# One step of a pipelined attention loop: two feature projections placed earlier in the orders of TensorE and ScalarE

## The chip, the cores and the metric

The kernel runs on one core of a Trainium2 chip. Its engines work side by side from instruction streams of their own and meet at semaphores: TensorE (PE in the rows, PEld for its weight loads), VectorE (DVE), ScalarE (ACT), GpSimd (POOL) and SyncE (SP), which issues most DMAs. The metric is the device time of one execution in microseconds; lower is better.

## The reference

A small language-model tower is computed for 32 sequences of 256 tokens: an encoding of the token positions, a linear-attention block, and a block of soft-routed experts. Cut to the attention block, where the change lies:

```python
qkv = (x @ W_qkv).reshape(b, n, 3, H, DH)          # H = 12 heads of DH = 16
q_p, k_p = _phi(q, random_features), _phi(k, random_features)
#   _phi(t) = exp(t . rf^T - 0.5 |t|^2) / sqrt(64)   64 random features
kv = einsum('bhnm,bhnd->bhmd', k_p, v)
out = einsum('bhnm,bhmd->bhnd', q_p, kv)
normalizer = einsum('bhnm,bhm->bhn', q_p, k_p.sum(axis=2))[..., None]
x_attn = (out / (normalizer + 1e-6)) @ W_proj + b_proj
y = layernorm(x + x_attn) * gamma + beta
```

## The kernel before

The kernel has four parts that follow each other: `encode` (the token encoding, about the first 75 us), `attend` (lines 473 to 1134), `experts` and `combine`. The first half of `attend` is a loop over NI = 16 steps of two sequences each. The steps are pipelined by hand: in pass n of the loop TensorE does the feature work of step n (called A in the code) and the output work of step m = n - 1 (called B). The loop has 17 passes, the first without B and the last without A. The second half of `attend` computes the gates of the experts and their slots and follows the loop.

TensorE's pieces of one step, each a small function:

- QK(n,c), line 611: the q and k projections of one third c of the heads, 4 matmuls of 256 columns (8 instructions in the trace) that use half the rows of the array each, into banks 0 and 1. It waits for the Square of the third before.
- V(n), line 600: the v projection into banks 4 and 5. It waits until ScalarE has copied KV of the step before out of these banks (`kv_ev`).
- Q(n,c), line 620: the query features of third c out of the squared projections `fs`, into banks 2 and 3. It waits for its Square (`f_sq`) and for the Exp of the Q before.
- K(n,c), line 634: the key features of third c into banks 4 and 5. It waits for the Square and for the Exp of the K before (`k_exp`); K(n,0) waits for the copy of V.
- KV(n), line 645: keys times values into banks 4 and 5, after the last key Exp.
- KVT(m), line 656: transposes of KV into banks 6 and 7, after VectorE has read the projected output of two steps back there (`y_g`).
- OUT(m), line 662: the denominators of both sequences into banks 0 and 1, then the outputs into banks 6 and 7.
- PROJ(m,b), line 681: the output projection of sequence b into bank 6 + b, after VectorE has divided its output (`o_ev`).

ScalarE's pieces: `sq_(n,c)` (line 952, the Square of a projection, banks 0 and 1 into `fs[c]`), `q_` and `k_` (lines 959 and 965, the Exps of Q and K), `va_` (line 972, the copy of V), `kvT_` (line 980, the copy of KV), `kvo_` (line 987, half of the transposed KV) and `den_` (line 994, the denominators out of banks 0 and 1). QK(n,2) waits for both `den_` copies of step n - 1, as it writes the banks in which the denominators lie:

```python
        def QK(n, c):
            if NC_ * n + c:
                pe.wait_ge(f_sq, NC_ * n + c)
            if c == 2 and n:
                pe.wait_ge(o_den, 2 * n)
```

VectorE does the other half of the transposed KV (line 548), two reciprocals of the denominators (line 842), each with the product that divides the output (line 847), then for each sequence the residual, statistics and scaling of the projected output (lines 855 to 871), and the next residual of the step before that (lines 818 to 834). GpSimd takes the powers and normalizes for the experts. SyncE stores one residual tile per step.

The order of the pieces is written out by hand, once for TensorE (lines 685 to 710) and once for ScalarE (lines 996 to 1015). The engines take their instructions in that order.

Of the kernel before, what the change touches and what calls it, by code (L numbers as in the profile page):

```python
# [22 lines left out]
NI = NB // 2  # L23
# [449 lines left out]
def attend(nc, ctx, sem, sb, bank, g):  # L473
# [80 lines left out]
    def both_slots(b):  # L554
        return pair[2 + b][:, :].rearrange("p (u n) -> p u n", u=2)[:, :, 0:2 * XW]
# [36 lines left out]
    def _(pe):  # L592
        mm, tr = nc.tensor.matmul, nc.tensor.transpose

        def V(n):
            if n:
                pe.wait_ge(kv_ev, n)
            for b in two:
                for r in two:
                    ins = mm(bank[4 + r][:, b * D:(b + 1) * D], eT[64 * r:64 * r + 64, 2 * n + b, :],  # L600
                             wv[64 * r:64 * r + 64, :], start=True, stop=True)
            ins.then_inc(v_mm, 1)
# [6 lines that stand above are left out]
            for a in two:  # L609
                for r in two:  # L610
                    ins = mm(bank[r][:, a * S:(a + 1) * S], wqk[64 * r:64 * r + 64, c, a, :],  # L611
                             eT[64 * r:64 * r + 64, 2 * n:2 * n + 2, :], start=True, stop=True)
            ins.then_inc(qk_mm, 1)
# [10 lines left out]
        def K(n, c):  # L624
            pe.wait_ge(f_sq, NC_ * n + c + 1)
            if c:
                pe.wait_ge(k_exp, NC_ * n + c)
            else:
                pe.wait_ge(v_ev, n + 1)
            for r in two:  # L630
                for b in two:
                    for j in two:
                        t = 2 * r + b
                        ins = mm(bank[4 + j][:, t * P:(t + 1) * P], fs[c][64 * j:64 * j + 64, r, 1, b * P:(b + 1) * P],  # L634
                                 rfs[64 * j:64 * j + 64, :, :].rearrange("p h m -> p (h m)"), start=True, stop=True)
            ins.then_inc(k_mm, 1)
# [40 lines left out]
        def PROJ(m, b):  # L677
            pe.wait_ge(o_ev, 2 * m + b + 1)
            for r in two:
                for c in two:  # L680
                    ins = mm(bank[6 + b][:, r * D:(r + 1) * D], xaT[0:F + c, b, c, r * P:(r + 1) * P], wp[c][:, :],
                             start=c == 0, stop=c == 1)
            ins.then_inc(pj_mm, 1)

        pe.wait_ge(s_init, INIT)
        for n in range(NI + 1):
            m, A, B = n - 1, n < NI, n > 0
            if A:
                QK(n, 0)
                V(n)  # L690
                Q(n, 0)
                QK(n, 1)
            if B:
                KVT(m)
            if A:
                K(n, 0)
                Q(n, 1)
            if B:
                OUT(m)
            if A:  # L700
                K(n, 1)
                QK(n, 2)
                Q(n, 2)
                K(n, 2)
            if B:
                PROJ(m, 0)
            if A:
                KV(n)
            if B:
                PROJ(m, 1)  # L710
# [232 lines left out]
    @block.scalar  # L943
    def _(act):
        f = nc.scalar.activation

        def sq_(n, c):
            act.wait_ge(qk_mm, NC_ * n + c + 1)
            if n:
                act.wait_ge(q_mm, NC_ * (n - 1) + c + 1)  # L950
                act.wait_ge(k_mm, NC_ * (n - 1) + c + 1)
            f(fs[c][:, :, :, :].rearrange("p r a n -> p (r a n)"), pair[0][:, :], ACT.Square,  # L952
              bias=cst[:, C_SHIFT:C_SHIFT + 1]).then_inc(f_sq, 1)

        def q_(n, c):
            act.wait_ge(q_mm, NC_ * n + c + 1)
            if n >= 2:
                act.wait_ge(o_mm, 2 * (n - 2) + 2)
            f(qp[n % 2][:, c, :, :, :, :].rearrange("p g r b n -> p (g r b n)"), pair[1][:, :], ACT.Exp).then_inc(q_exp, 1)

        def k_(n, c):
            act.wait_ge(k_mm, NC_ * n + c + 1)
            if n:
                act.wait_ge(kv_mm, n)
            f(kp[:, :, 4 * c:4 * c + 4, :].rearrange("p t (g h) m -> p g t (h m)", g=2),  # L965
              pair[2][:, :].rearrange("p (g t n) -> p g t n", g=2, t=4), ACT.Exp).then_inc(k_exp, 1)

        def va_(n):
            act.wait_ge(v_mm, n + 1)
            if n:  # L970
                act.wait_ge(kv_mm, n)
            f(va[:, :, :, :, 0:3 * DH].rearrange("p r b t d -> p r (b t) d"),
              pair[2][:, :].rearrange("p (r x) -> p r x", r=R)[:, :, 0:2 * D].rearrange("p r (t d) -> p r t d", d=3 * DH),
              ACT.Copy).then_inc(v_ev, 1)

        def kvT_(n):
            act.wait_ge(kv_mm, n + 1)
            if n:
                act.wait_ge(kt_mm, n)
            f(kvT[:, :, :], pair[2][:, :].rearrange("p (b x) -> p b x", b=2)[:, :, 0:KT], ACT.Copy,  # L980
              scale=KV_SCALE).then_inc(kv_ev, 1)

        def kvo_(m):
            act.wait_ge(kt_mm, m + 1)
            if m:
                act.wait_ge(o_mm, 2 * m)
            kv_heads(lambda out, src: f(out, src, ACT.Copy), 0).then_inc(kt_a, 1)

        def den_(m):
            for b in two:  # L990
                act.wait_ge(d_mm, 2 * m + b + 1)
                if m:
                    act.wait_ge(o_rcp, 2 * (m - 1) + b + 1)
                f(den[:, b, :], bank[b][0:F, :], ACT.Identity, bias=cst[0:F, C_EPS:C_EPS + 1]).then_inc(o_den, 1)  # L994

        for n in range(NI + 1):
            m, A, B = n - 1, n < NI, n > 0
            if A:
                sq_(n, 0)
                va_(n)  # L1000
                q_(n, 0)
                sq_(n, 1)
            if B:
                kvo_(m)
            if A:
                k_(n, 0)
                q_(n, 1)
            if B:
                den_(m)
            if A:  # L1010
                k_(n, 1)
                sq_(n, 2)
                q_(n, 2)
                k_(n, 2)
                kvT_(n)

        def xnT_(i):
            act.wait_ge(t_mm, i + 1)
            if i == 0:
                act.wait_ge(q_mm, NC_ * NI)  # L1020
                act.wait_ge(k_mm, NC_ * NI)
            if i >= 2:
                act.wait_ge(l_mm, i - 1)
                act.wait_ge(lT_mm, i - 1)
            f(xnT[i % 2], pair[0][0:F, :], ACT.Copy).then_inc(t_ev, 1)

        def comb(i):
            act.wait_ge(cT_mm, i + 1)
            if i >= 2:
                act.wait_ge(s_cT[i % 2], 16 * (i // 2))  # L1030
            f(cT[i % 2][:, :, :].rearrange("p b s -> p (b s)"), bank[2], ACT.Exp).then_inc(c_exp, 1)

        def disp(i):
            act.wait_ge(dT_mm, i + 1)
            if i >= 2:
                act.wait_ge(sl_mm, 2 * (i - 2) + 2)
            f(dT[i % 2][:, :, :].rearrange("p t n -> p (t n)"), bank[3], ACT.Exp).then_inc(d_exp, 1)

        def copy_(i):
            act.wait_ge(sl_mm, 2 * i + 2)  # L1040
            if i >= 2:
                act.wait_ge(sl_y, 2 * (i - 2) + 1)
            f(cp[0][i % 2].rearrange("p (u t) n -> p u (t n)", u=2), both_slots(0), ACT.Copy).then_inc(sl_cp[0], 1)

        def ss_(i, b):
            act.wait_ge(sl_cp[b], i + 1)
            if i:
                act.wait_ge(sl_r, 2 * (i - 1) + b + 1)
            for q in range(GQ):
                ins = f(sqj[GQ * b + q], cp[b][i % 2][:, q, :], ACT.Square, scale=float(D ** -0.5), accum_out=ssq[:, b, q:q + 1])  # L1050
            ins.then_inc(sl_sq, 1)

        xnT_(0)
        xnT_(1)
        comb(0)
        disp(0)
        for i in range(NI):
            if i + 2 < NI:
                xnT_(i + 2)
            if i + 1 < NI:  # L1060
                comb(i + 1)
            copy_(i)
            if i + 1 < NI:
                disp(i + 1)
            ss_(i, 0)
            ss_(i, 1)
# [1029 lines left out]
```

## Time and profile before

| | us |
|---|---|
| Median of 3 runs | 1501.61 |
| Lowest and highest run | 1494.65, 1502.1 |
| The profiled execution | 1495.54 |
| Its span, first to last instruction | 1493.8 |
| TensorE busy | 1309.4 |
| VectorE busy | 923.9 |
| ScalarE busy | 736.3 |
| GpSimd busy | 477.2 |

The profile is of one execution. Its own time is its span plus 1.7 us around it. A busy time of TensorE is modelled at the ends of matmuls, so spacings from start to start are the surer numbers. A row of the timeline merges instructions of one line that follow each other: start, length, engine, line, what is written and read, and in brackets the idle time of the engine ahead of it with what ended it.

### The profile page before, as it was taken

The numbers are of one execution on the slowest core, as the hardware profiler recorded it, in microseconds if no ns is written. First come the engines' busy times: TensorE is split into PE (matmuls) and PEld (weight loads), VectorE is DVE, ScalarE is ACT, GpSimd is POOL, SyncE is SP. The second block draws the span as 40 slices with busy tenths as digits, with TensorE's granted clock in tenths as the row PEclk, the third lists the DMA queues.
The fourth block names the chain that finished last, engine by engine and source line by source line (L and its number), as shares of the span: only waits on it lengthen the run. The fifth ranks groups of instructions, "written<-read, shape, count | busy, mean of one in ns | idle before, by whom it ended". The sixth has DMA issues, their size and how long they took to land. (4 is left out here: it accounts for less than half of the span.)

```text
span 1493.8 us, 27486 instructions
## 1 busy us (share of the span) xinstructions
PE 1309.4 (88%) x9688; PEld 1084.4 (73%) x9688; DVE 923.9 (62%) x1864; ACT 736.3 (49%) x1536; POOL 477.2 (32%) x391
## 2 busy tenths in 40 slices
PE   4389999999979997799999999999999999998734
PEld 2256666666657766689888888888898898897633
DVE  7627677667778875755556647556565575562234
ACT  5365556555527773564554545544646446453100
POOL 2603344344442222342242332332523323322100
PEclk9999999999999998899999999999999999999977
DMA  2000000000014553152633633625436326237797
GB/s 40 0 1 23 12 22 22 23 12 23 22 50 127 160 159 117 32 140 74 177 93 86 180 84 84 187 74 140 133 84 182 87 73 193 84 102 214 223 293 257
DMA packets 168746, 152.76 MB, mean 102 GB/s; under 512 B 26897, under 2 KB 163186, under 8 KB 168658
## 3 DMA queue, kind: packets, MB, share of 16 engines
q1 hardware_dynamic: 164306, 145.30, 33.6%
q10 hardware_dynamic: 4352, 6.29, 1.1%
q8 instruction: 54, 0.88, 0.3%
q14 instruction: 34, 0.28, 0.1%
HBM read 94.93 MB, written 41.94 MB: 92 GB/s over the span
## 5 line engine op out<-in xcount | busy, mean ns | idle before, releaser
L1953 POOL TENSOR_TENSOR x_w1l<-x_w1r,x_w1h 128x1024 fp32r<-128x1024 f32 x64 | 152.5, 2383 | 245.0 <-ACT x_w1h L1828 245.0
L1899 ACT ACTIVATE x_gl<-pair,x_b1T 128x512 f32<-128x512 f32 x128 | 88.0, 687 | 234.1 <-PE pair L1572 233.9
L1752 DVE SCALAR_TENSOR_TENSOR x_av<-pair,x_b1T,x_gl 128x512 f32<-128x512 f32 x128 | 96.0, 750 | 152.0 <-ACT x_gl L1899 151.4
L1588 PE MATMUL pair<-x_w2r,x_av 128*128 128x192 f32 x1024 | 177.9, 327 | 6.9 <-DVE x_av L1752 6.3
L1588 PEld LDWEIGHTS pair<-x_w2r,x_av 128*128 128x128 f32 x1024 | 166.6, 190 | 9.5 <-DVE x_av L1752 8.0
L1568 PE MATMUL pair<-x_sAh,x_w1h 128*128 128x512 f32 x256 | 111.0, 434 | 10.0 <-POOL x_w1l L1953 7.3
L842 DVE RECIPROCAL a_rden<-a_den 96x512 f32<-96x512 f32 x32 | 107.0, 3344 | 2.7 <-ACT a_den L994 2.7
L1569 PE MATMUL pair<-x_sAl,x_w1h 128*128 128x512 f32 x256 | 100.7, 393 | 0.0
L1570 PE MATMUL pair<-x_sAh,x_w1l 128*128 128x512 f32 x256 | 100.5, 393 | 0.0
L1571 PE MATMUL pair<-x_sB,x_w1h 128*128 128x512 f32 x256 | 100.5, 392 | 0.0
L1572 PE MATMUL pair<-x_sB,x_w1l 128*128 128x512 f32 x256 | 100.3, 392 | 0.0
L620 PE MATMUL pair<-a_fs,rfs 64*128 64x512 f32 x192 | 52.9, 628 | 29.8 <-ACT a_fs L952 29.8
L1652 DVE TENSOR_REDUCE arena<-arena 128x128 f32<-128x512 f32 x64 | 67.3, 1095 | 12.8 <-ACT arena L1832 12.6
L1530 PE MATMUL pair<-arena 128*128 128x128 f32 x512 | 67.7, 282 | 7.4 <-ACT arena L1876 7.4
L1530 PEld LDWEIGHTS pair<-arena 128*128 128x128 f32 x512 | 63.3, 195 | 10.7 <-ACT arena L1876 9.8
L1982 POOL TENSOR_TENSOR x_exd<-x_exd,x_rzi 128x512 f32<-128x512 f32 x32 | 33.3, 1040 | 114.1 <-DVE x_rzi L1723 114.1
L952 ACT ACTIVATE a_fs<-pair,cst 128x1024 f32<-128x1024 f32 x48 | 53.3, 1110 | 30.5 <-PE pair L611 30.5
L1828 ACT ACTIVATE x_w1h<-x_w1r 128x1024 fp32r<-128x1024 f32 x64 | 67.2, 1049 | 0.0
L965 ACT ACTIVATE arena<-pair 128x1024 f32<-128x1024 f32 x48 | 49.0, 1022 | 33.3 <-PE pair L634 31.9
L1491 PE MATMUL pair<-arena 128*128 128x128 f32 x512 | 64.4, 280 | 0.8 <-issue 0.8
L1108 POOL TENSOR_SCALAR a_xc<-a_h,a_mv,a_f 128x192 f32<-128x192 f32 x64 | 63.6, 1007 | 1.7
L1491 PEld LDWEIGHTS pair<-arena 128*128 128x128 f32 x512 | 61.8, 196 | 2.3 <-issue 1.6
(239 smaller groups left out, 3101.7 us busy)
## 6 DMA issues: line engine op xcount, KB each, us to landing
x_w1r<-in_L_ffn_w SPq DMA_DIRECT2D x64, 256.0 KB, 3.1
x_w1r<-in_L_ffn_w SPq DMA_DIRECT2D x128, 128.0 KB, 3.0
yn_d<-a_qp SPq DMA_DIRECT2D x16, 768.0 KB, 3.3
x_w2r<-in_L_ffn_w SPq DMA_DIRECT2D x32, 384.0 KB, 3.3
x_oS<-x_os SPq DMA_DIRECT2D x128, 96.0 KB, 2.2
c_o2b<-o_d SPq DMA_DIRECT2D x16, 768.0 KB, 9.8
arena<-yn_d SPq DMA_DIRECT2D x14, 768.0 KB, 7.5
h_d<-a_h SPq DMA_DIRECT2D x16, 384.0 KB, 2.5
```

The lines of the kernel that those rows point to most:

```text
L842: v.reciprocal(rden[:, b, :], den[:, b, :]).then_inc(o_rcp, 1)
L1491: ins = mm(bank[5][:, j * P:(j + 1) * P], ykT[:, c, t * P:(t + 1) * P], seT[:, c, t, :], start=c == 0, stop=c == 1)
L1530: ins = mm(bank[slots2_bank(k, i)][:, j * P:(j + 1) * P], yk[:, 4 * q + j, c * P:(c + 1) * P], dm[:, 4 * q + j, :], start=True, stop=True)
L1568: mm(out, wh[:, 0, c, cols], sAh[:, e, :], start=True, stop=False)
L1569: mm(out, wh[:, 0, c, cols], sAl[:, e, :], start=False, stop=False)
L1570: mm(out, wl[:, 0, c, cols], sAh[:, e, :], start=False, stop=False)
L1571: mm(out, wh[:, 1, c, cols], sB[:, e, :], start=False, stop=False)
L1572: ins = mm(out, wl[:, 1, c, cols], sB[:, e, :], start=False, stop=True)
L1588: ins = mm(out, av[:, (NHC * e + h) % (NHC + 2), cols], w2r[e % 2][:, h, :], start=h == 0, stop=h == NHC - 1)
L1752: v.scalar_tensor_tensor(av[:, n % (NHC + 2), :], bank[n % 2][:, :], b1T[:, c:c + 1], gl[n % 2][:, :], ALU.add, ALU.mult).then_inc(u_act, 1)
L1899: f_(gl[n % 2][:, :], bank[2 + n % 2][:, :], ACT.Gelu_apprx_tanh, bias=b1T[:, c:c + 1]).then_inc(u_gl, 1)
L1953: p.tensor_tensor(w1l[j % 2][:, :, :, :].rearrange("p a c n -> p (a c n)"), w1r[j % 2][:, :, :, :].rearrange("p a c n -> p (a c n)"), w1h[ ...
```

## The change

In TensorE's order two pieces are moved. QK(n,2) goes ahead of K(n,1). QK(n+1,0) no longer opens pass n+1; it stands in pass n between PROJ(m,0) and KV(n), and QK(0,0) stands ahead of the loop. In ScalarE's order the Squares are moved likewise: `sq_(n,2)` ahead of `k_(n,1)`, `sq_(n+1,0)` ahead of `kvT_(n)`. No piece is changed, and no wait is added or removed.

```diff
         pe.wait_ge(s_init, INIT)
+        QK(0, 0)
         for n in range(NI + 1):
             m, A, B = n - 1, n < NI, n > 0
             if A:
-                QK(n, 0)
                 V(n)
                 Q(n, 0)
                 QK(n, 1)
...
             if B:
                 OUT(m)
             if A:
+                QK(n, 2)
                 K(n, 1)
-                QK(n, 2)
                 Q(n, 2)
                 K(n, 2)
             if B:
                 PROJ(m, 0)
+            if n + 1 < NI:
+                QK(n + 1, 0)
             if A:
                 KV(n)
             if B:
...
+        sq_(0, 0)
         for n in range(NI + 1):
             m, A, B = n - 1, n < NI, n > 0
             if A:
-                sq_(n, 0)
                 va_(n)
                 q_(n, 0)
                 sq_(n, 1)
...
             if B:
                 den_(m)
             if A:
+                sq_(n, 2)
                 k_(n, 1)
-                sq_(n, 2)
                 q_(n, 2)
                 k_(n, 2)
+            if n + 1 < NI:
+                sq_(n + 1, 0)
+            if A:
                 kvT_(n)
```

## Rows read from the trace of the kernel before

**Rows 1.** The page: busy times of TensorE, and the granted clock in 40 slices.

```profile
PE 1309.4 (88%) x9688; PEld 1084.4 (73%) x9688; DVE 923.9 (62%) x1864; ACT 736.3 (49%) x1536; POOL 477.2 (32%) x391
...
PEclk9999999999999998899999999999999999999977
```

**Rows 2.** Windows: stretch, length, busy of PE, PEld, DVE, ACT, POOL, granted clock, DMA.

```profile
251.60:411.00 159.40, 145.34 (x1443) 101.50 (x1438) 118.53 (x280) 92.02 (x140) 67.85 (x69) 1.00 0.06 21
420.00:424.00 4.00, 2.93 (x22) 1.54 (x24) 3.80 (x20) 1.45 (x7) 0.68 (x1) 0.54 0.14 52
```

**Rows 3.** Waits, 100 to 410 us: total, times, longest; TensorE's and one weight load's.

```profile
PE pair L620 <- ACT a_fs L952: 26.9, 29, 1.3
...
PEld pair L645 <- issue: 3.1, 14, 0.2
```

**Rows 4.** Timeline of TensorE: step 1's second QK, one whole step, the handoff.

```profile
96.43 1.03 PE L611 MATMUL pair<-arena 64*128 64x256 f32 x8
...
381.11 3.65 PE L662 MATMUL pair<-a_qp,a_kvo 128*32 128x256 f32 x48
384.69 1.16 PE L634 MATMUL pair<-rfs,a_fs 64*128 64x128 f32 x16
385.69 1.03 PE L611 MATMUL pair<-arena 64*128 64x256 f32 x8
387.98 1.13 PE L620 MATMUL pair<-a_fs,rfs 64*128 64x512 f32 x4 [1.26 <-ACT a_fs L952]
388.95 1.06 PE L634 MATMUL pair<-rfs,a_fs 64*128 64x128 f32 x16
389.93 1.57 PE L681 MATMUL pair<-wp,a_xaT 96*128 96x192 f32 x8
391.44 2.82 PE L645 MATMUL pair<-arena 128*64 128x192 f32 x32
394.19 1.57 PE L681 MATMUL pair<-wp,a_xaT 96*128 96x192 f32 x8
395.69 1.14 PE L611 MATMUL pair<-arena 64*128 64x256 f32 x8
396.66 0.82 PE L600 MATMUL pair<-arena 64*128 64x192 f32 x8
398.04 1.13 PE L620 MATMUL pair<-a_fs,rfs 64*128 64x512 f32 x4 [0.56 <-ACT a_fs L952]
399.00 1.03 PE L611 MATMUL pair<-arena 64*128 64x256 f32 x8
399.96 0.88 PE L656 MATMUL pair<-cst,a_kvT 128*128 128x128 f32 x6
...
419.55 0.55 PE L656 MATMUL pair<-cst,a_kvT 128*128 128x128 f32 x3 [1.85 <-DVE a_yg L871]
421.17 6.59 PE L662 MATMUL pair<-a_qp,a_kvo 128*32 128x256 f32 x48 [1.07 <-ACT a_kvo L987]
```

**Rows 5.** Timeline of ScalarE in that step: denominators, key Exp, Squares, copies of KV and V.

```profile
383.09 0.68 ACT L994 ACTIVATE a_den<-pair,cst 96x512 f32<-96x512 f32 x1 [0.18 <-PE pair L662]
385.90 1.02 ACT L965 ACTIVATE arena<-pair 128x1024 f32<-128x1024 f32 x1 [2.12 <-PE pair L634]
386.82 1.11 ACT L952 ACTIVATE a_fs<-pair,cst 128x1024 f32<-128x1024 f32 x1
...
394.31 0.81 ACT L980 ACTIVATE a_kvT<-pair 128x768 f32<-128x768 f32 x1 [3.21 <-PE pair L645]
396.87 1.11 ACT L952 ACTIVATE a_fs<-pair,cst 128x1024 f32<-128x1024 f32 x1 [1.76 <-PE pair L611]
397.88 0.80 ACT L972 ACTIVATE arena<-pair 128x768 f32<-128x768 f32 x1
```

**Rows 6.** Timeline of VectorE in that step: both products, and the last read of PROJ(m,1).

```profile
386.46 0.69 DVE L847 TENSOR_TENSOR a_xaT<-pair,a_rden 96x512 f32<-96x512 f32 x1
...
390.44 0.69 DVE L847 TENSOR_TENSOR a_xaT<-pair,a_rden 96x512 f32<-96x512 f32 x1
...
397.15 0.74 DVE L871 SCALAR_TENSOR_TENSOR a_yg<-pair,a_mv,arena 128x192 f32<-128x192 f32 x2
```

## The prediction, made before the changed kernel was run

> **What bounds the kernel now.** I began with the page: one core, TensorE busy 88% of the span, and its granted clock in 40 slices [rows 1]. A share of the whole span says little about one stage, so I asked for stretches next. The attention loop of 16 steps runs from about 75 to 432 us. In eight steady steps of it TensorE is busy for 145.3 of 159.4 us, VectorE for 118.5, ScalarE for 92.0 and GpSimd for 67.9, at a granted clock of 1.00 [rows 2]. TensorE is thus the fullest engine, with 14 us without work in 159 us. The view of waits says what it waits for in these stretches: 26.9 us in 29 waits on the ScalarE Squares of line 952, and nothing else by name [rows 3]. The timeline of one step shows where they are: the third feature product (line 620) waits 1.26 us, the next step's first one 0.56 us [rows 4]. In both cases TensorE has issued a projection QK and needs its Square at once, with too little or nothing to do meanwhile. The step is 21.61 us: the second QK is at 96.43 us in step 1 and at 399.00 us in step 15, 14 steps later [rows 4].
>
> I name the parts by their functions: QK, V, Q, K, KV, KVT, OUT, PROJ on TensorE; sq, q, k, va, kvT, den on ScalarE.
>
> **First edit: QK(n,2) and its Square ahead of K(n,1).** Nothing is added or taken away; no DMA is moved, and the queues of SP and POOL are untouched. From the start of OUT to Q(n,2) takes 387.98 - 381.11 = 6.87 us now: 3.58 for OUT, 1.00 for K(n,1), then 2.29 from QK to Q, the time of QK and its Square [rows 4]. In the new order QK begins at OUT + 3.58 and K(n,1) runs beside the Square. Q(n,2) still cannot come before QK + 2.29, and the work in between is 0.97 (a QK, from 395.69 to 396.66) plus 1.00 (a K) = 1.97. So Q comes at OUT + 5.87: a gain of 1.00 us, and 0.32 of the 1.26 us of waiting is left. Three conditions hang on it.
> - QK(n,2) writes the banks in which OUT left its denominators, so it waits for the second den copy. That ends at 383.77; the new QK would start where K(n,1) starts now, at 384.69 [rows 4, 5]. It has 0.92 us in hand.
> - ScalarE runs in order: k(n,1) now stands behind the Square. The Square starts 1.13 us after its QK (386.82 against 385.69), the next activation follows a Square by 1.01 us (396.87 to 397.88) and takes 1.02, so k(n,1) ends at QK + 3.16. K(n,2), which waits for it, would start at QK + 2.29 + 0.97 = 3.26 [rows 4, 5]. It fits by 0.10 us, so this is the tightest place; I put it at nothing and allow 0.2 us per step, 3 us in all, in the range.
> - q(n,2) is moved only with Q. PROJ(m,0) moves to OUT + 5.87 + 0.97 + 0.98 = 7.82; the first VectorE product that it waits for ends at OUT + 6.04 (387.15) [rows 4, 6].
>
> The third feature product occurs in all 16 steps: 16 x 1.00 = **16.0 us**. Bounds: nothing below, since the 0.10 us may be short everywhere; 16 x 1.26 = 20.2 above, if all of the wait goes.
>
> **Second edit: QK(n+1,0) between PROJ(m,0) and KV(n), its Square ahead of kvT(n).** Now QK stands behind PROJ(m,1), then V for 1.38 us up to Q, of which 0.56 is waiting [rows 4]. After it, KV and PROJ(m,1) cover the Square: they take 2.75 + 1.50 us, against the 2.29 that Q needs after its QK. V to Q should fall to 1.38 - 0.56 = 0.82. QK itself costs the same 0.97 wherever it stands. It occurs 15 times: 15 x 0.56 = **8.4 us**; bounds nothing and 8.4. What must hold:
> - KV and PROJ(m,1) come 0.97 us later against PROJ(m,0). Their inputs are ready: the second product ends at OUT + 10.02 (391.13), PROJ(m,1) comes at OUT + 7.82 + 1.51 + 0.97 + 2.75 = 13.05 [rows 4, 6].
> - V(n+1) writes the banks of KV(n), so it waits for kvT. That ends 3.68 us after the start of KV (395.12 against 391.44), V would come at 2.75 + 1.50 = 4.25: 0.57 in hand [rows 4, 5]. The moved Square is out of ScalarE's way by then: it ends 1.13 + 1.11 = 2.24 us after its QK starts, KV at 0.97 + 2.82 = 3.79. Today QK covers this wait as well, 1.54 us in hand; with it gone 0.57 is left.
> - KVT waits until VectorE has read PROJ(m,1) out of the bank. That read ends 3.70 us after the start of PROJ(m,1) (397.89 against 394.19), and KVT would come at 1.50 + 0.82 + 0.96 + 0.96 = 4.24: 0.54 in hand [rows 4, 6]. Today it has 2.07. This is what is late next.
> - VectorE's work per step is 118.5 / 159.4 x 21.61 = 16.1 us, so it does not bound a step of 20.05 us.
>
> **Changes of tile shape.** QK uses half the rows of the array, PROJ and KV all of them. The move adds one pair of such changes per step. The rows show no price: a half-height QK followed by a full-height KVT takes 0.96 us, and one followed by the half-height V takes 0.97 [rows 4]. The weight loads ahead of KV do show 3.1 us without work in 14 steps, 0.22 each [rows 3], which lies under matmuls; as a bound I price two of them at 2 x 0.22 x 15 = 6.6 us. I take zero, by these equal spacings, which are the same kind of change. The Trainium skill ("TensorE: Matmul & The Clock Gate", Part 3, The mechanism) says that a weight load overlaps matmuls in flight only where the row groups differ, which speaks against mixing half and full heights: by it the sum would lose up to those 6.6 us, by the rows nothing.
>
> **The sum.** 16.0 + 8.4 = 24.4 us, a step of 21.61 - 1.56 = 20.05 us. Behind the loop everything depends on its end, so I count it as shifted whole. The profiled execution took 1495.54 us (span 1493.8): 1495.5 - 24.4 = 1471.1. The median of the runs shown is 1501.61, 6.1 above it, with one of three runs near the profile; the same gain from there gives 1477.2. I take 1474, between the two.
>
> **The rivals.**
> 1. The changes of tile shape cost what I bounded them at: 24.4 - 6.6 = 17.8 us of gain, 1477.7 us from the profile and 1483.8 from the median. For it: the idle weight loads. Against it: equal spacings of 0.96 and 0.97. Chance 0.12.
> 2. The waits only change their name. K(n,2) waits on k(n,1), or V on kvT, or KVT on VectorE, since in each place the cover falls to 0.10, 0.57 and 0.54 us. For no measurable change 16.9 of the 24.4 us must come back, 1.13 per step, which gives 1495.5 - 24.4 + 16.9 = 1488.0 us or more. It decides from a chain that is 1.13 us longer than what it has in hand: 1.23 at K(n,2), or 1.70 at V, or 1.67 at KVT. The Squares and Exps of the rows keep their 1.11 and 1.02 us [rows 5], which speaks against it. Chance 0.05.
> 3. Slower: TensorE's clock. In the handoff behind the loop TensorE waits twice, 1.85 and 1.07 us, then the granted clock is 0.54 in 420 to 424 us, the lower level (1.2 GHz) for most of it, and the last OUT takes 6.59 us where the one in the loop takes 3.65 [rows 2, 4]. Such a stretch costs 2.94 us per 6.59. If the shift by 24 us puts later stretches with short waits (the page shows two slices of 8 tenths, 560 to 635 us [rows 1]) at the lower level, the gain is used up. To be slower by 7.5 us, 31.9 us must be lost, 72 us more at the lower level; at 80 us the time is 1495.5 - 24.4 + 35.7 = 1506.8. Against it: the loop is at 1.00 already with its waits, and has fewer after the change. Chance 0.03.
>
> That the edit does not do what it says is hard to see: the orders are written out by hand on both engines, and the first den condition is the only one that could hold QK(n,2) back.
>
> **How the numbers follow.** My forecast has 0.80. The measurement can tell about 0.5%, 7.5 us, from no change. My forecast and the first rival lie beyond that on the fast side: 0.92. The second rival gives 0.05 for within, the third 0.03 for slower. For the range, the lower end takes the profile's level with 20.2 + 8.4 = 28.6 us of gain, 1466.9, and rounds down to 1466 for a clock in the handoff that may come out better. The upper end takes the median's level with 17.8 us, 1483.8, and 2 us of the 3 for the tight k(n,1): 1486. Rivals 2 and 3 lie outside.
>
> **What would show it.** Right: the step in steady state is 20.0 to 20.1 us; the wait before the third Q is about 0.3 us; the first Q follows V by 0.8 us; QK(n,2) comes 3.6 us after OUT; TensorE's clock stays at 1.00 in the loop. The first rival would show as KV starting over 1.1 us after the moved QK, or that QK over 1.6 us after PROJ(m,0). The second would show as TensorE waits on line 965 (before K), 980 (before V) or 871 (before KVT) in every step. The third would show as granted clocks below 1.00 in stretches where they were 1.00, with the step itself shorter as forecast. I would be wrong in kind if the step got shorter by 1.5 us and the stages behind it longer by as much.

## The result and the profile after

| | before | after |
|---|---|---|
| Median of the runs, us | 1499.94 (4 runs) | 1475.91 (4 runs) |
| Lowest and highest | 1494.65, 1502.1 | 1474.31, 1479.77 |
| The profiled execution | 1495.54 | 1477.13 |
| Ratio, with its 95% interval | | 0.9856 [0.9833, 0.9879] |

The change is worth 24.0 us between the medians, 21.6 us by the ratio. Run again beside another kernel (e9 below) it gave 1475.68 against 1497.96, 0.9846 [0.9824, 0.9869]. The forecast of 1474 us lies 1.9 us below the median.

TensorE in steady steps of the changed loop, first its busy times (columns as in rows 2), then its waits:

```profile
232.00:392.00 160.00, 157.42 (x1542) 110.43 (x1540) 124.51 (x301) 100.51 (x151) 70.77 (x72) 1.00 0.06 21
```

```profile
PE pair L620 <- ACT a_fs L954: 4.9, 15, 0.3
```

TensorE was busy 91% of such a stretch before and is busy 98% now, at the same granted clock of 1.00. Of its waits on Squares, 26.9 us from 100 to 410 us [rows 3], 4.9 are left from 100 to 388, all 0.3 long. The timeline of one step, TensorE:

```profile
360.82 3.65 PE L662 MATMUL pair<-a_qp,a_kvo 128*32 128x256 f32 x48
364.40 1.13 PE L611 MATMUL pair<-arena 64*128 64x256 f32 x8
365.37 1.06 PE L634 MATMUL pair<-rfs,a_fs 64*128 64x128 f32 x16
366.75 1.13 PE L620 MATMUL pair<-a_fs,rfs 64*128 64x512 f32 x4 [0.32 <-ACT a_fs L954]
367.75 1.16 PE L634 MATMUL pair<-rfs,a_fs 64*128 64x128 f32 x16
368.85 1.57 PE L681 MATMUL pair<-wp,a_xaT 96*128 96x192 f32 x8
370.35 1.14 PE L611 MATMUL pair<-arena 64*128 64x256 f32 x8
371.41 2.82 PE L645 MATMUL pair<-arena 128*64 128x192 f32 x32
374.16 1.57 PE L681 MATMUL pair<-wp,a_xaT 96*128 96x192 f32 x8
375.67 0.92 PE L600 MATMUL pair<-arena 64*128 64x192 f32 x8
376.42 1.02 PE L620 MATMUL pair<-a_fs,rfs 64*128 64x512 f32 x4
377.28 1.03 PE L611 MATMUL pair<-arena 64*128 64x256 f32 x8
378.24 0.88 PE L656 MATMUL pair<-cst,a_kvT 128*128 128x128 f32 x6
...
381.00 3.65 PE L662 MATMUL pair<-a_qp,a_kvo 128*32 128x256 f32 x48
```

From OUT to OUT it is 381.00 - 360.82 = 20.18 us, where it was 21.61 and 20.05 had been forecast. The wait ahead of the third Q is 0.32 as worked out, the one ahead of the first Q is gone. ScalarE and VectorE in the same step, the activations and the read that were said to be late next:

```profile
362.80 0.68 ACT L996 ACTIVATE a_den<-pair,cst 96x512 f32<-96x512 f32 x1 [0.18 <-PE pair L662]
365.58 1.11 ACT L954 ACTIVATE a_fs<-pair,cst 128x1024 f32<-128x1024 f32 x1 [2.10 <-PE pair L611]
366.60 1.01 ACT L967 ACTIVATE arena<-pair 128x1024 f32<-128x1024 f32 x1
...
374.28 0.81 ACT L982 ACTIVATE a_kvT<-pair 128x768 f32<-128x768 f32 x1 [1.64 <-PE pair L645]
```

```profile
377.12 0.74 DVE L873 SCALAR_TENSOR_TENSOR a_yg<-pair,a_mv,arena 128x192 f32<-128x192 f32 x2
```

The key Exp ends at 367.61 and K(n,2) starts at 367.75. The copy of KV ends at 375.09, V starts at 375.67: 0.58 in hand. The read ends at 377.86, KVT starts at 378.24: 0.38 in hand. The second denominator copy ends at 363.48, QK(n,2) starts at 364.40: 0.92 in hand, as before.

Where the gain was along the way, by start times of the same piece in both traces (from the timelines):

| piece | before | after | difference |
|---|---|---|---|
| second QK of step 1 | 96.43 | 94.76 | -1.7 |
| last KV of the loop | 413.04 | 390.53 | -22.5 |
| first transposes of the gate stage | 433.47 | 412.26 | -21.2 |
| second gate logits | 443.47 | 423.73 | -19.7 |
| last gate logits | 547.23 | 527.60 | -19.6 |
| first expert matmul (line 1568) | 635.9 | 613.8 | -22.1 |
| end of span | 1493.8 | 1475.4 | -18.4 |

The loop gains 22.5 us. The handoff behind it, up to the second gate logits, gives back 2.8 in these two executions (it varies: 3.1 in e9, which is the same kernel, and 1.1 in e4, whose loop step is the same); between the last gate logits and the first expert matmul 2.5 are regained, and the rest loses 3.7. The last two are differences between single executions whose times scatter by 5 to 7 us; I did not take them apart. The handoff could be read. Before, TensorE's clock was low for the last OUT only and the pieces behind it were at full length. After, it looks like this:

```profile
398.66 5.34 PE L662 MATMUL pair<-a_qp,a_kvo 128*32 128x256 f32 x48 [1.07 <-ACT a_kvo L989]
405.56 1.57 PE L681 MATMUL pair<-wp,a_xaT 96*128 96x192 f32 x8 [1.56 <-DVE a_xaT L849]
409.54 2.93 PE L681 MATMUL pair<-wp,a_xaT 96*128 96x192 f32 x8 [2.41 <-DVE a_xaT L849]
412.26 1.92 PE L722 MATMUL pair<-cst,a_xn 128*96 128x128 f32 x8
415.28 3.78 PE L733 MATMUL pair<-phiT,a_fs 96*128 96x128 f32 x16 [1.11 <-ACT a_fs L1030]
```

```profile
412.00:416.00 4.00, 2.89 (x13) 2.28 (x12) 2.25 (x9) 1.02 (x1) 1.02 (x1) 0.50 0.00 0
```

The last OUT is shorter than before, 5.34 against 6.59 us [rows 4], and that buys nothing, since PROJ waits 1.56 us for VectorE behind it. But the last PROJ takes 2.93 us where the others take 1.57, and the stretch behind it is granted 0.50, the lower level. The low clock has moved from a piece with cover to pieces without.

### The profile page after: what moved, and what is told of

It is laid out like the page before. It is cut to its first block and busy times, and to the rows that moved or that the text cites. A ratio compares the mean times of both kernels' runs of the same rounds, so it can differ in the third digit from the quotient of the medians.

```text
span 1475.4 us, 27486 instructions
## 1 busy us (share of the span) xinstructions
PE 1311.8 (89%) x9688; PEld 1086.7 (74%) x9688; DVE 922.8 (63%) x1864; ACT 739.1 (50%) x1536; POOL 477.4 (32%) x391
## 3 DMA queue, kind: packets, MB, share of 16 engines
q1 hardware_dynamic: 164306, 145.30, 33.7%
## 5 line engine op out<-in xcount | busy, mean ns | idle before, releaser
L1573 PEld LDWEIGHTS pair<-x_sAh,x_w1h 128*128 128x128 f32 x256 | 48.4, 189 | 20.6 <-POOL x_w1l L1958 7.4
L1099 POOL TENSOR_TENSOR a_rs<-a_ve,half 128x4 f32<-128x4 f32 x16 | 16.4, 1025 | 142.2 <-DVE a_ve L877 142.2
## 6 DMA issues: line engine op xcount, KB each, us to landing
c_o2b<-o_d SPq DMA_DIRECT2D x16, 768.0 KB, 10.2
```

The lines of the kernel that those rows point to most:

```text
L1573: mm(out, wh[:, 0, c, cols], sAh[:, e, :], start=True, stop=False)
```

## The experiments

Each is compared with runs of the kernel before on the same chip. The comparison with the changed kernel goes over those ratios, except in e9 and e10, which shared a chip. Steps are read from start to start in a steady part of the loop.

**The edits one by one: e1 and e2.** e1 is the kernel before with the first edit only:

```diff
-                K(n, 1)
                 QK(n, 2)
+                K(n, 1)
                 Q(n, 2)
...
-                k_(n, 1)
                 sq_(n, 2)
+                k_(n, 1)
                 q_(n, 2)
```

> The kernel before with the first edit alone (the third QK and its Square ahead of K(n,1)). My theory: the two edits remove two separate waits and their gains add. The step falls from 21.61 to 20.6 to 20.8 us: the wait ahead of the third Q falls from 1.26 to 0.32 us, the one ahead of the first Q stays 0.56, and K(n,2) and PROJ(m,0) together lose about 0.15 us to the key Exp that now stands behind the Square. 14 to 16 us below the kernel before. The rival (one chain sets the step, and removing one wait lengthens the other): the 0.56 grows to over 1 us and the gain is under 8 us.

e2 is the changed kernel with those two pairs of lines in the old order, so that it holds the second edit only.

> The kernel before with the second edit alone (the next step's first QK and its Square between PROJ(m,0) and KV(n)). My theory: the wait of 0.56 us ahead of the first Q is gone, the 1.26 us ahead of the third stay, the step is 21.0 to 21.2 us, 6.5 to 9 us below the kernel before. The rival (gain comes only with the first edit): the step stays within 0.2 us of 21.61.

e1 gave 1484.81 us against 1494.93, 0.9918 [0.9893, 0.9943], 12.3 us by the ratio; e2 gave 1487.8, 0.9942 [0.9921, 0.9963], 8.7 us. Their timelines of TensorE, e1 first:

```profile
349.21 3.65 PE L662 MATMUL pair<-a_qp,a_kvo 128*32 128x256 f32 x48
...
356.15 1.16 PE L634 MATMUL pair<-rfs,a_fs 64*128 64x128 f32 x16
357.24 1.57 PE L681 MATMUL pair<-wp,a_xaT 96*128 96x192 f32 x8
...
365.35 1.13 PE L620 MATMUL pair<-a_fs,rfs 64*128 64x512 f32 x4 [0.56 <-ACT a_fs L952]
...
370.03 2.35 PE L662 MATMUL pair<-a_qp,a_kvo 128*32 128x256 f32 x28
```

```profile
345.78 0.92 PE L600 MATMUL pair<-arena 64*128 64x192 f32 x8
...
357.99 1.13 PE L620 MATMUL pair<-a_fs,rfs 64*128 64x512 f32 x4 [1.26 <-ACT a_fs L954]
...
366.76 0.92 PE L600 MATMUL pair<-arena 64*128 64x192 f32 x8
```

e1's step is 20.82 us (0.79 gained), e2's 20.98 (0.63; 0.02 under what I gave), and the sum, 1.42, is what both together gain, 1.43. The waits are separate: e1 keeps the 0.56 unchanged, e2 the 1.26. The rivals, one chain behind both, fall. e1 came out 1.7 us under the lower end of my 14 to 16, since its step is 0.02 to 0.22 us longer than I had set it. The rows show part of it: K(n,2) to PROJ(m,0) takes 357.24 - 356.15 = 1.09 us, where it took 0.98.

**What ScalarE's part is worth: e3, e5 and e4.** e3 has the first edit's lines of TensorE and leaves ScalarE in its old order.

> The first edit on TensorE alone: QK(n,2) goes ahead of K(n,1), ScalarE still does the key Exp first and the Square behind it. My theory: the order on ScalarE is what pays. The Exp waits for K(n,1), so the Square starts about 3.1 us after its QK instead of 1.13, and the third Q comes 4.2 us after QK(n,2), where K(n,1) and QK(n,2) together took 3.29 to it before: the step grows by 0.9 to 1.0 us, and the kernel is 13 to 16 us slower than before. The rival (the TensorE order alone gives the gain): 10 us or more faster than before.

It gave 1536.57 us against 1494.93, 1.0258 [1.0208, 1.0308]: 38.6 us slower by the ratio, and my number was 13 to 16. The direction and the start of it were right, the size was not. Its window and two stretches of its timeline of TensorE:

```profile
100.00:400.00 300.00, 265.56 (x2438) 189.43 (x2436) 197.77 (x466) 158.53 (x243) 105.46 (x108) 0.94 0.05 17
```

```profile
279.35 1.13 PE L620 MATMUL pair<-a_fs,rfs 64*128 64x512 f32 x4 [2.13 <-ACT a_fs L952]
...
282.81 2.82 PE L645 MATMUL pair<-arena 128*64 128x192 f32 x32
...
374.07 1.53 PE L620 MATMUL pair<-a_fs,rfs 64*128 64x512 f32 x4 [2.13 <-ACT a_fs L952]
375.38 1.93 PE L634 MATMUL pair<-rfs,a_fs 64*128 64x128 f32 x16
...
379.14 2.82 PE L645 MATMUL pair<-arena 128*64 128x192 f32 x32
```

From QK(n,2), which starts at 369.92, to Q(n,2) is 4.15 us where K and QK took 3.29 before: 0.86 as expected. From there to KV is 5.07 us, where it was 3.46 [rows 4]: 1.61 more, in pieces that do the same work. The step is 24.09 us, 2.48 longer, times 16 is 39.7. In the loop (100 to 400 us) the granted clock is 0.94 where it was 1.00. The slow stretch stands behind the wait of 2.13 us in eleven of the twelve steps from 103 to 390 us. In the twelfth, around 280 us, the wait is as long, but Q to KV takes 3.46 us, the granted clock is 1.00 and the step is 22.47 us: a wait of this length does not bring the clock down each time, and where it does not, the step is 1.62 us shorter. e5 tests that reading: e3 with

```diff
         def Q(n, c):
+            if c == 2:
+                pe.wait_ge(q_exp, NC_ * n + c)
+                for _ in range(14):
+                    tr(bank[2][:, 0:P], ident, ident)
```

> Run e3 (the first edit on TensorE alone) again, with 14 transposes of the identity into bank 2 ahead of the third Q, in each step; nothing reads what they write. In e3 TensorE waits 2.13 us there and the granted clock falls behind it, so that K(n,2) and PROJ(m,0) take 3.9 us from start to start of the next where they take 2.5. My theory: the wait brings the clock down, and 1.9 us of filling keeps it up. The step falls from 24.08 to 22.5 to 22.7 us, the clock in the loop is 1.00, and the kernel is 13 to 17 us slower than before. The rival (the slow stretch comes from something else behind the Square): K(n,2) and PROJ(m,0) stay at 3.9 us and the kernel stays over 30 us slower than before.

It gave 1508.89 us against 1496.98, 1.008 [1.0045, 1.0115], 12.0 us slower by the ratio, 1 us under my lower end and with it in the interval. Its windows and timeline:

```profile
100.00:400.00 300.00, 286.81 (x2796) 207.51 (x2793) 210.05 (x498) 166.94 (x254) 111.73 (x114) 1.00 0.05 19
```

```profile
353.69 1.75 PE L619 MATMUL pair<-cst 128*128 128x128 f32 x14
355.89 1.13 PE L624 MATMUL pair<-a_fs,rfs 64*128 64x512 f32 x4 [0.45 <-ACT a_fs L956]
...
359.34 2.82 PE L649 MATMUL pair<-arena 128*64 128x192 f32 x32
```

Q still comes 4.16 us after its QK, which starts at 351.73, but the clock is 1.00 and Q to KV is 3.45 us again, so the step is 22.48. Useless matmuls in the gap give back 26.6 us of the 38.6. The Trainium skill ("TensorE: Matmul & The Clock Gate", HAM oscillation — how this bites in real kernels) tells of a loop whose wait, for a DMA of about 3 to 5 us, brings the clock down anew in every pass. In e3 a wait of 2.13 us did so in eleven of twelve passes, each 24.09 us long against 22.48.

e4 asks the same of the second edit: the changed kernel with `sq_(n + 1, 0)` behind `kvT_(n)`.

> The changed kernel with the moved first Square put behind the copy of KV on ScalarE; TensorE's order as changed. My theory: nothing changes, since KV and PROJ(m,1) cover more than the Square needs: the copy starts 2.87 us after KV, the Square follows it and ends 4.7 us after KV, the first Q would come at 5.0. Within 2 us of the changed kernel, step 20.1 to 20.3 us. The rival (the Square's place ahead of the copy is needed): the step is over 20.5 us and the kernel over 5 us slower than the changed one.

It gave 1473.35 us, 0.9838 [0.9805, 0.9872]; the changed kernel has 0.9856. Its step is 20.18 us to the digit, and the Square now runs from 355.19 to 356.30 in its trace, the first Q starts at 356.62. Here ScalarE's order is free, by 0.3 us. In the first edit the gain hangs on it: without it the step is 0.87 us longer than before even at the full clock (e5), with it 0.79 shorter (e1).

**What is left in the step: e6 and e7.** e6 is the changed kernel with

```diff
+            if n + 1 < NI:
+                QK(n + 1, 0)
             if B:
                 PROJ(m, 0)
-            if n + 1 < NI:
-                QK(n + 1, 0)
```

> The changed kernel with QK(n+1,0) ahead of PROJ(m,0) instead of behind it, so that it follows K(n,2), whose matmuls use half the rows as its own do, and the added pair of shape changes is gone. KV came 1.06 us after the moved QK, 0.09 more than a QK takes elsewhere. My theory: the 0.09 is the price of the shape change on the way to KV; the step falls by 0.05 to 0.15 us, to 20.0 to 20.1, too little for the times to tell. The rival (the 0.09 and the slower PROJ(m,0) have another cause): the step stays at 20.18 us.

```profile
345.44 1.16 PE L634 MATMUL pair<-rfs,a_fs 64*128 64x128 f32 x16
346.40 1.06 PE L611 MATMUL pair<-arena 64*128 64x256 f32 x8
347.39 1.57 PE L681 MATMUL pair<-wp,a_xaT 96*128 96x192 f32 x8
348.90 2.82 PE L645 MATMUL pair<-arena 128*64 128x192 f32 x32
```

The step, from an OUT at 338.50 to the next at 358.48, is 19.98 us, 0.20 less than the changed kernel's, a little more than forecast. From K(n,2) to KV the same pieces take 348.90 - 345.44 = 3.46 us; in the changed kernel 371.41 - 367.75 = 3.66. So the odd 0.09 ahead of KV is gone, and so is the 0.12 ahead of PROJ(m,0). The order of the pieces has a price of its own, of this size. Whether it is the shape of the tiles or how early their weights can be loaded is not told apart by this. Its time, 1471.76 in two runs, 0.9826 [0.9778, 0.9874], cannot be told from the changed kernel's.

e7 is the changed kernel with OUT in two pieces:

```diff
-            for b in two:
-                heads_out(m, b, 0, bank[6 + b]).then_inc(o_mm, 1)
+            heads_out(m, 0, 0, bank[6]).then_inc(o_mm, 1)
+
+        def OUT1(m):
+            heads_out(m, 1, 0, bank[7]).then_inc(o_mm, 1)
...
                 QK(n, 2)
                 K(n, 1)
+            if B:
+                OUT1(m)
+            if A:
                 Q(n, 2)
```

> The changed kernel with the last quarter of OUT (the outputs of the second sequence) moved from ahead of QK(n,2) to behind K(n,1). It tests what is left: 0.32 us of waiting ahead of the third Q, and 0.15 us at K(n,2) behind the key Exp. My theory: both are short cover behind QK(n,2), and 0.9 us of OUT fills them: no wait ahead of the third Q, the step is 19.6 to 19.8 us, 6 to 9 us below the changed kernel, about 30 below the kernel before. The rival: QK(n,2) now comes just as the second denominator copy ends (0.02 us in hand), and what is gained behind it is lost ahead of it: step over 20.1 us.

```profile
336.89 2.79 PE L662 MATMUL pair<-a_qp,a_kvo 128*32 128x256 f32 x36
339.70 1.13 PE L611 MATMUL pair<-arena 64*128 64x256 f32 x8
...
342.65 1.13 PE L620 MATMUL pair<-a_fs,rfs 64*128 64x512 f32 x4
343.61 1.06 PE L634 MATMUL pair<-rfs,a_fs 64*128 64x128 f32 x16
344.60 1.57 PE L683 MATMUL pair<-wp,a_xaT 96*128 96x192 f32 x8
```

No wait is named on TensorE in the loop any more, and K(n,2) to PROJ(m,0) is 0.99 us again, now that the key Exp is done in time. The next OUT starts at 356.75, so the step is 19.86 us, 0.06 over my range: OUT in two pieces with QK and K between takes 5.76 us to Q, against 5.55 for the pieces elsewhere. The time is 1469.71, 0.9808 [0.9771, 0.9844], 7.2 us below the changed kernel by the ratios and 5.7 by e9's. The intervals overlap, so the 0.32 us per step in the trace are what shows the gain.

**The handoff: e8.** The changed kernel with transposes that nobody reads in TensorE's waits behind the loop:

```diff
+        def fill(k):
+            for _ in range(k):
+                tr(bank[2][:, 0:P], ident, ident)
...
+                if m == NI - 1 and b:
+                    pe.wait_ge(q_exp, NC_ * NI)
+                    fill(12)
...
+            if m == NI - 1:
+                fill(7)
...
+            if m == NI - 1:
+                fill(16)
...
+            if i == 0:
+                fill(7)
```

They stand in KVT, OUT, PROJ and the gate logits, in this order.

> The changed kernel with transposes of the identity into bank 2, read by nobody, in TensorE's waits behind the loop: 12 in the last KVT, 7 ahead of the last OUT, 16 ahead of each of the last two PROJ, 7 ahead of the first gate logits. In the changed kernel the granted clock falls there, the last PROJ takes 2.93 us instead of 1.57, the transposes 1.92 instead of 1.04 and the first logits 3.78 instead of 2.05. My theory: that is where 2 of the 4 to 6 us went that the loop gained and the end did not show; the handoff stays at 1.00, and from the last KV to the second set of transposes it gets 3 to 4 us shorter. The rival (the clock falls whatever stands there, or VectorE sets the handoff): under 1 us shorter.

```profile
398.70 3.65 PE L669 MATMUL pair<-a_qp,a_kvo 128*32 128x256 f32 x48 [0.30 <-ACT a_kvo L1002]
...
409.59 1.57 PE L692 MATMUL pair<-wp,a_xaT 96*128 96x192 f32 x8 [0.66 <-DVE a_xaT L862]
413.14 2.05 PE L746 MATMUL pair<-phiT,a_fs 96*128 96x128 f32 x16 [0.34 <-ACT a_fs L1043]
...
421.41 3.17 PE L746 MATMUL pair<-phiT,a_fs 96*128 96x128 f32 x16
```

OUT, PROJ and the first logits take what they take at the full clock. From the last KV (390.58) to the second transposes (416.75) it is 26.2 us, against 30.5 in the changed kernel: 4.3 shorter, above my 3 to 4. But this stretch is not the same in all traces without filling: it is 30.8 us in e9 and 28.1 in e4 and in e6, whose first logits take 2.05 us with nothing filled in. So the filling is worth 1.9 to 4.6 us up to there.

Little of it lasts in e8. At the second logits 2.4 us are left (30.8 against 33.2), as TensorE waits for VectorE ahead of them. Then the low clock comes after all: it is 0.57 from 420 to 424 us, and the second logits take 3.17 us where they take 2.02 in the changed kernel. At the last gate logits 0.6 us are left (136.5 us behind the last KV, against 137.1; in e4 it is 135.2). The kernel gave 1470.68, 0.9816 [0.9782, 0.985]; by time alone it is not clear of the changed kernel. What e8 shows is that the filled waits keep the clock up where they stand, and not that the kernel is faster for it.

**All together: e9 and e10.** e9 is the changed kernel again, e10 has e6, e7 and e8 in one.

> The changed kernel itself once more, on the same chip as the next kernel, to compare with. 20 to 25 us below the kernel before, step 20.18 us.

> The changed kernel with the three edits of e6, e7 and e8 together: QK(n+1,0) ahead of PROJ(m,0), the last quarter of OUT behind K(n,1), and the handoff filled. My theory: they act at separate places. The step is 19.86 us with the quarter of OUT moved, and loses the 0.09 us in front of KV as well: 19.75 to 19.8 us, 15 x 0.4 = 6 us below the changed kernel in the loop and 3 us in the handoff, 7 to 10 us in all. The rival (TensorE's own work is the floor and the places share their gain, or the stages behind the loop take it back): under 4 us below the changed kernel.

e9 gave 1475.68 us (1473.4 to 1478.64) and e10 1465.03 (1464.19 to 1465.56), five runs each; against the kernel before, 0.9846 [0.9824, 0.9869] and 0.9775 [0.9754, 0.9796]. e10 is 10.7 us below the changed kernel, a little above my 7 to 10. Its step:

```profile
334.46 2.79 PE L669 MATMUL pair<-a_qp,a_kvo 128*32 128x256 f32 x36
...
354.12 2.79 PE L669 MATMUL pair<-a_qp,a_kvo 128*32 128x256 f32 x36
```

19.66 us, 0.1 under what I gave; in 100 to 380 us TensorE is busy 279.67 of 280. The last KV starts 7.6 us earlier than in e9 (383.00 against 390.55), where I gave 6, and the last gate logits 10.2 us earlier (517.43 against 527.63), so 2.6 us come from the handoff, where I gave 3. Here its second logits take 1.95 us, and the gain of the filling lasts. The version beats both kernels, 33.7 us below the kernel before by its ratio.

## Why the prediction held, point by point

- **What bounds the loop.** Right: TensorE is the full engine, and the two waits on Squares were its loss. e1 and e2 show that they are separate and add. Two readings were loose, and the sum does not use them: the 159.4 us called eight steps are 7.4 steps, and the 26.9 us of waiting belong to the 310 us of rows 3.
- **First edit, 1.00 us per step.** Right in its mechanism; e1 measured 0.79. The 0.32 us of remaining waiting came to the digit. The term that was mis-sized is the one put at nothing: k(n,1) behind the Square. K(n,2) "fits by 0.10", I wrote, with 0.2 us allowed. K(n,2) and PROJ(m,0) came 0.15 us late together. Another 0.06 is in the turnaround itself: QK to Q took 2.35 us (366.75 - 364.40) and not 2.29. e7 and e6 take the 0.11 to 0.12 ahead of PROJ(m,0) away, e7 by having the Exp done early, e6 by putting a QK there.
- **Second edit, 0.56 us per step.** Right; e2 measured 0.63. V with Q and the next QK turned out 0.17 us cheaper than my 0.82 + 0.96 (0.75 + 0.86), and the moved QK 0.09 dearer ahead of KV.
- **The shape changes.** I took zero by equal spacings elsewhere. The 0.09 us is a price of 1.4 us in 15 steps, a fifth of the bound; e6 makes it vanish. The first rival had a true core, and not its size: KV came 1.06 us after the moved QK, where over 1.1 was its sign.
- **The second rival.** No wait came in place of the old ones. The margins were 0.58 us at V (0.57 forecast), 0.38 at KVT (0.54) and 0.92 at QK(n,2) (0.92).
- **The third rival.** The clock stayed at 1.00 in the loop. In the handoff it fell at other pieces and took 2.8 us back by the second logits. Of these e8 recovers 2.4 there, but 0.6 by the last gate logits; e10 recovers 2.6 by then. I had the handoff in the text as a place where the clock falls, but the sum counted everything behind the loop as shifted whole, which was too simple, by 2.8 us in this execution and by 1.1 in e4's.
- **The sum.** 24.4 us forecast; the loop gained 22.5, and the medians differ by 24.0 and 22.3, the ratios by 21.6 and 23.1. The loop's gain less what the handoff gave back is 19.7 us at the second gate logits and 22.1 at the first expert matmul, so that the medians' 24.0 lies so near to 24.4 is in part scatter. The forecast time took a level between the profiled execution and the median of before, 1498.4, which happened to be 1.5 under the median of all four runs.

## What to carry to other kernels

Where the fullest engine hands a result to another and needs the answer, count the work that stands between the two against the other engine's turnaround, here 2.29 us from QK to Q, and move independent pieces there from its own stream; the gain is the gap less what the new neighbours lose. Change the order on both engines together: the in-order engine on the other side may have to serve the new order first, and the same edit made the kernel 12 us faster with it and 39 us slower without, 12 of them with the clock held up (e5) and the rest from the clock. Then check the piece that was pushed back on that engine, as its consumer becomes the next one late.

## What the runs showed that I had not expected

- A wait of 2.13 us in each step of the loop cost 3.7 us and not 2.1: the granted clock fell behind it in eleven of twelve steps (0.94 over the loop) and the next three pieces took 5.07 us instead of 3.46 in the step shown. With 1.3 us in the same place it stayed at 1.00. Filling the wait with matmuls that nobody reads was worth 26.6 us (e3 against e5).
- The same pieces cost up to 0.2 us more or less per step by what stands around them: from QK to the next piece it is 1.06 us when KV follows, 0.96 to 0.99 with other pieces, and 0.94 with K in e7.
- Behind the loop, the low clock moved from a piece whose length was covered by VectorE to pieces that were not, and that took 2.8 of the 22.5 us gained. Where it falls differs from trace to trace: from the last KV to the second transposes it is 28.1 to 30.8 us without filling in the changed kernel and its variants e4, e6, e7 and e9, and 26.2 before the change and with filling.
